# The tail of the last self-attention batch: rows dealt anew, and output projection, moments and first shift moved into the block before

## The edit

The last batch's steps go to 22 instead of 19. Its row units are dealt by a table (cumulative, in eighths of a batch's units) instead of three a step from step 13, and stand behind the step's product with v instead of ahead of it. The last split of the queries moves from step 13 to step 15. The shift of batch 0 is made in steps up to 20, the two halves of the output projection in steps 21 and 22, and residual and moments among the row maxima of step 22. The cross block starts with the store of shift 0; shift 1 is turned behind the first column scores.

```diff
@@ top level, shared by both blocks
+def shift_parts(nc, pool, g, b):
+    nmax, nrest, m_parts = g["nmax"], g["nrest"], g["m_parts"]
+    ch = Steps(pool, g["shift_chain"], b, 4)
...
+def turn_shift(nc, pe, g, b, bank, c0):
+    m_parts, identb = g["m_parts"], g["identb"]
+    pe.wait_ge(g["mparts_ready"], b + 1)
+    for q in range(QT):
+        c = c0 + q * P // 2
+        last = nc.tensor.transpose(bank.ap()[0:PARTS * XH, c:c + P // 2].bitcast(BF16),
+                                   m_parts[:, q, :, :].rearrange("p c h -> p (c h)"), identb[:, :])
+    last.then_inc(g["shift_turned"], 1)
+
+def copy_shift(nc, act, g, b, bank, c0):
+    act.wait_ge(g["shift_turned"], b + 1 + 1)
+    nc.scalar.activation(g["m_T"][:, :], bank.ap()[0:PARTS * XH, c0:c0 + S // 2].bitcast(BF16),
+                         ACT.Copy).then_inc(g["shift_copied"], 1)
@@ self block
-        ROW_STEP = 13
+        ROWS_DONE = {13: 0, 14: 2, 15: 2, 16: 4, 17: 6, 18: 8, 19: 11, 20: 12, 21: 13, 22: 16}
+        LAST_STEP = 22
@@
         def row_units(plan, t):
-            n = ROW_LEAD * plan.rows
-            each = -(-n // (H + 4 - ROW_STEP))
-            return [(j // plan.rows, j % plan.rows) for j in range(each * (t - ROW_STEP), min(each * (t - ROW_STEP + 1), n))
-                    ] if t >= ROW_STEP else []
+            each = plan.rows // 8
+            return [(j // plan.rows, j % plan.rows)
+                    for j in range(each * ROWS_DONE.get(t - 1, 0), each * ROWS_DONE.get(t, 0))]
@@ gpsimd, after the last batch
+            pool.wait_ge(first_rows, 1)
+            shift_parts(nc, pool, g, 0)
@@ scalar, after the last batch
+                copy_shift(nc, act, g, 0, ps2[1], 512)
@@ tensor, def step(pl, plan, t)
+                if t % 4 == 3 and (t >= 7 or not pl.first) and t < H + 4:
+                    pv_four(pl, t - 7)
+                if t == H + 4:
+                    turn_shift(nc, pe, g, 0, ps2[1], 512)
+                if t == H + 5:
+                    pe.wait_ge(z_copied, B * (H // 4))
+                if t >= H + 5:
+                    out_proj(nc, psT, z_T, o_T, t - H - 5).then_inc(o_made, 1)
                 if pl.last:
                     for rb, i in row_units(plan, t):
...
                         row_scores_unit(nc, pe, g, plan, rb, i, row_scores)
-                if t % 4 == 3 and (t >= 7 or not pl.first):
-                    pv_four(pl, t - 7)
@@
-                for t in range(H + 4):
+                for t in range(LAST_STEP + 1):
                     step(Place(B - 1, False, True), plan, t)
@@ vector
+            def last_moments():
+                dve.wait_ge(o_made, 2)
+                nc.vector.tensor_tensor(res[:, :, :], psT[:, 0:S].rearrange("p (q d) -> p q d", q=QT),
+                                        x_n[:, 2 * B - 2:2 * B, :], ALU.add).then_inc(o_out, 1)
+                dve.wait_ge(o_out, 1)
+                moments(nc, Steps(dve, tail_chain, 0, 2), res, stats, mv, var3_ready, passed)
@@
                     if pl.last:
-                        for rb, i in row_units(plan, t):
+                        units = row_units(plan, t)
+                        for n, (rb, i) in enumerate(units):
                             dve.wait_ge(row_scores, rb * plan.rows + i + 1)
                             row_max_unit(nc, g, plan, rb, i, row_max)
+                            if rb == 0 and i == plan.rows - 1:
+                                dve.wait_ge(row_max, plan.rows + 2)
+                                dve.sem_inc(first_rows, 1)
+                            if t == LAST_STEP and n == len(units) // 3 - 1:
+                                last_moments()
@@
-                    if t == (13 if pl.last else 15) and not pl.first:
+                    if t == 15 and not pl.first:
                         dve.wait_ge(proj_dve, pl.emptied("q"))
                         chq.link(nc.vector.tensor_tensor(rot[:, 0, 0:S], rot[:, 0, 0:S], rot[:, 1, 0:S], ALU.add))
@@ cross block, tensor
+                        if u == 0 and first:
+                            turn_shift(nc, pe, g, 1, psx[1], S // 2)
...
-                out_proj(nc, psx[0], z_Ts, o_T, 0).then_inc(o_made, 1)
-                turn_shift(0, psx[1])
-                out_proj(nc, psx[0], z_Ts, o_T, 1).then_inc(o_made, 1)
-
-                pe.wait_ge(shift_copied, 1)
-                turn_shift(1, psx[1], S // 2)
                 pe.wait_ge(ops_loaded, ALL_OPS)
                 bodies(pe, body)
@@ cross block, scalar
+                        if u == 0 and first:
+                            act.wait_ge(shift_loaded, 16 + 1)
+                            copy_shift(nc, act, g, 1, psx[1], S // 2)
...
-                copy_shift(0, psx[1])
-                copy_shift(1, psx[1], S // 2)
@@ cross block, vector
-            dve.wait_ge(o_made, 2)
-            nc.vector.tensor_tensor(res[:, :, :], psx[0][:, 0:S].rearrange("p (q d) -> p q d", q=QT),
-                                    x_n[:, 2 * B - 2:2 * B, :], ALU.add).then_inc(o_out, 1)
-            dve.wait_ge(o_out, 1)
-            moments(nc, Steps(dve, tail_chain, 0, 2), res, stats, mv, var3_ready, passed)
-
             nc.vector.memset(psx[0][:, 0:S], 0.0).then_inc(psum_zeroed, 1)
```

More of the change, by code:

```diff
@@ L176, in build @@
             k_op = sb("k_op", [P, B, XH, SK], BF16, att)
+            nrest = sb("nrest", [P, QT, XH], scope=att)
+            m_parts = sb("m_parts", [P, QT, PARTS, XH], BF16, att)
+            m_T = sb("m_T", [PARTS * XH, S], BF16, att)
+            first_rows = sem("first_rows"); shift_chain = sem("shift_chain"); mparts_ready = sem("mparts_ready")
+            shift_turned = sem("shift_turned"); shift_copied = sem("shift_copied")
+            o_made = sem("o_made"); o_out = sem("o_out"); tail_chain = sem("tail_chain"); var3_ready = sem("var3_ready")
             self_block(nc, locals())
@@ L247, in row_max_unit @@
                             negate=True).then_inc(done, 1)
+def shift_parts(nc, pool, g, b):
+    nmax, nrest, m_parts = g["nmax"], g["nrest"], g["m_parts"]
+    ch = Steps(pool, g["shift_chain"], b, 4)
+    ch.link(nc.gpsimd.tensor_scalar(nrest[:, :, :], nmax[:, b, :, :], SHIFT_MAX, None, ALU.min))
+    ch.link(nc.gpsimd.tensor_copy(m_parts[:, :, 0, :], nrest[:, :, :]))
+    ch.link(nc.gpsimd.tensor_tensor(nrest[:, :, :], nrest[:, :, :], m_parts[:, :, 0, :], ALU.subtract))
+    ch.link(nc.gpsimd.tensor_copy(m_parts[:, :, 1, :], nrest[:, :, :]))
+    nc.gpsimd.tensor_tensor(m_parts[:, :, 2, :], nrest[:, :, :], m_parts[:, :, 1, :],
+                            ALU.subtract).then_inc(g["mparts_ready"], 1)
+    ch.done()
+def turn_shift(nc, pe, g, b, bank, c0):
[10 more added lines that the diff above has]
+                         ACT.Copy).then_inc(g["shift_copied"], 1)
 def self_block(nc, g):
@@ L262, in self_block @@
                        "ops_loaded", "res", "stats", "mv", "rstd"))
-    early_open, row_scores, row_max = g["early_open"], g["row_scores"], g["row_max"]
+    early_open, row_scores, row_max, first_rows = g["early_open"], g["row_scores"], g["row_max"], g["first_rows"]
+    o_made, o_out, tail_chain, var3_ready, shift_turned = (
+        g[k] for k in ("o_made", "o_out", "tail_chain", "var3_ready", "shift_turned"))
     with ExitStack() as st:
@@ L624, in _ @@
             pe.sem_inc(prob_T_ready, 4)
+            pe.sem_inc(shift_turned, 1)
             def y_proj(b, j, bank):
@@ L926, in body @@
                 chq = Steps(dve, dve_q, b - 1, 4)
-                for t in range(H + 4 if pl.last else H):
+                for t in range(LAST_STEP + 1 if pl.last else H):
                     if t < H and t % 4 == 0:
@@ L1279, in cross_and_moe_block @@
      ps, ps2, psx, k_op, q_op, z_Ts, o_T, rot, q_parts, big, res, stats, mv, rstd, ops_loaded, w_loaded,
-     early_open, nmax, row_scores, row_max) = (
+     early_open, nmax, row_scores, row_max, m_T, mparts_ready, shift_turned, shift_copied, o_out, tail_chain,
+     var3_ready) = (
         g[k] for k in ("x_n", "x1b", "x1c", "x1_T", "x2_n", "ident", "identb", "xw_T", "xws_T", "cols", "cols_s",
@@ L1283, in cross_and_moe_block @@
                        "z_T", "o_T", "rot", "q_parts", "big", "res", "stats", "mv", "rstd", "ops_loaded",
-                       "w_loaded", "early_open", "nmax", "row_scores", "row_max"))
+                       "w_loaded", "early_open", "nmax", "row_scores", "row_max", "m_T", "mparts_ready",
+                       "shift_turned", "shift_copied", "o_out", "tail_chain", "var3_ready"))
     with ExitStack() as st:
@@ L1291, in sem @@
             return g["top"].enter_context(nc.semaphore(name))
-        nrest = sb("nrest", [P, QT, XH])
-        m_parts = sb("m_parts", [P, QT, PARTS, XH], BF16)
-        m_T = sb("m_T", [PARTS * XH, S], BF16)
         v_cur = sb("v_cur", [P, KT, XH, XD + 1])
@@ L1312, in cross_and_moe_block @@
         w1_cur = sb("w1_cur", [P, 2, 2, P])
-        o_made = sem("o_made"); o_out = sem("o_out"); var3_ready = sem("var3_ready"); rstd3_ready = sem("rstd3_ready")
```

(27 more changed lines are left out.)

## The program it belongs to

```python
def _L0_attn_ref(x, Q, K, V, O):
    ...
    masked = jnp.where(causal, scores, jnp.float32(-10000000000.0))
    attn = jax.nn.softmax(masked, axis=-1)
    z = jnp.einsum('bnqk,bnkh->bnqh', attn, v)
    z = jnp.transpose(z, (0, 2, 1, 3)).reshape(x.shape[0], s, -1)
    return jnp.einsum('ma,bqa->bqm', O, z)
...
x = _layernorm(x + _L0_attn_ref(x, L0_attn_Q, L0_attn_K, L0_attn_V, L0_attn_O), axis=-1)
x = _layernorm(x + _L0_xattn_ref(x, ctx_1024, ctx_1024, ..., mask_1x1xSxS2_bk1), axis=-1)
x = _layernorm(x + _L0_ffn_ref(x, ...), axis=-1)
```

## Baseline

| what | value |
|---|---|
| time, median of 3 runs | 317.9 us (316.71 to 318.99) |
| profiled execution, its own time | 317.95 us |
| its span | 316.2 us |
| PE busy | 274.4 us, 87% |
| DVE busy | 174.1 us, 55% |
| ACT busy | 162.7 us, 51% |
| POOL busy | 89.7 us, 28% |
| granted TensorE clock, mean | 0.968 |

### One profiled run, no edit

One profiled execution on the slowest core, in us unless ns is written; L12 is line 12 of the kernel. 1 busy time (PEld: TensorE's weight loads), 2 busy tenths in 40 slices (PEclk: granted clock), 3 DMA queues, 4 the chain that ended last, 5 costly groups with the idle time before them and its releaser, 6 DMA issues. The chain is left out here.

```text
span 316.2 us, 7099 instructions
## 1 busy us (share of the span) xinstructions
PE 274.4 (87%) x2200; PEld 206.5 (65%) x2200; DVE 174.1 (55%) x731; ACT 162.7 (51%) x456; POOL 89.7 (28%) x198
## 2 busy tenths in 40 slices
PE   0888899999999999999869479899895999999990
PEld 0865677686867868686767466566563376776690
DVE  0577546476785569476685047564665162333346
ACT  1337776777677676867622023346554643333420
POOL 0013534446343453436330120113233100000003
PEclk9999999999999999999979697999999899999997
DMA  8900100001012100301030001920000000000002
GB/s 222 319 9 11 38 15 0 10 20 35 2 60 50 33 17 0 100 19 34 3 93 10 7 6 39 270 64 6 1 0 7 1 1 2 0 0 2 0 0 66
DMA packets 23373, 12.43 MB, mean 39 GB/s; under 512 B 7362, under 2 KB 23077, under 8 KB 23333
## 3 DMA queue, kind: packets, MB, share of 16 engines
q1 hardware_dynamic: 22082, 11.38, 13.5%
q10 hardware_dynamic: 1254, 0.60, 0.7%
HBM read 10.18 MB, written 1.70 MB: 38 GB/s over the span
## 5 line engine op out<-in xcount | busy, mean ns | idle before, releaser
L488 POOL TENSOR_TENSOR prob<-prob,rinv 128x128 f32<-128x128 f32 x64 | 25.9, 404 | 99.7 <-DVE rinv L850 99.4
L490 POOL TENSOR_TENSOR prob<-prob,rinv 128x256 f32<-128x256 f32 x64 | 39.4, 616 | 0.0
L843 DVE CUSTOM_DVE_ANT_0 prob<-pd,causal 128x128 f32<-128x128 f32 x64 | 18.3, 285 | 33.5 <-PE pd L723 16.3
L629 PE MATMUL ps<-x_T,big 128*128 (+1 forms) x128 | 31.3, 386 | 2.3 <-ACT ctx_T L569 1.2
L541 ACT ACTIVATE prob<-prob,nmax 128x256 f32<-128x256 f32 x64 | 31.9, 498 | 0.0
L548 ACT ACTIVATE prob_T<-px 128x384 f32<-128x384 f32 x32 | 15.7, 490 | 28.3 <-PE px L735 28.2
L539 ACT ACTIVATE prob<-prob,nmax 128x128 f32<-128x128 f32 x64 | 25.3, 395 | 6.2 <-DVE nmax L845 6.2
L1112 PEld LDWEIGHTS pd<-k_op 128*128 128x128 f32 x224 | 26.3, 192 | 3.4 <-issue 2.9
L1217 DVE SCALAR_TENSOR_TENSOR k_op<-pd,comb,k_op 128x128 f32<-128x128 f32 x48 | 13.5, 344 | 26.9 <-PE pd L1112 26.9
L245 DVE TENSOR_REDUCE nmaxx<-ps 128x4 f32<-128x512 f32 x32 | 21.2, 688 | 11.1 <-PE ps L237 9.8
L1465 ACT ACTIVATE probx<-pd 128x1024 f32<-128x1024 f32 x16 | 16.4, 1025 | 20.6 <-PE pd L1563 20.6
(11 more groups left out here) (219 smaller groups left out, 607.4 us busy)
## 6 DMA issues: line engine op xcount, KB each, us to landing
q_op<-q_parts_d SPq DMA_DIRECT2D x12, 192.0 KB
big<-in_L_ffn_w SPq DMA_DIRECT2D x4, 512.0 KB, 7.6
k_op<-k_parts_d SPq DMA_DIRECT2D x36, 32.0 KB
q_parts_d<-q_parts SPq DMA_DIRECT2D x4, 192.0 KB, 1.9
y_T<-in_L_attn_Q SPq DMA_DIRECT2D x2, 256.0 KB, 4.1
z_T<-in_L_attn_K ACTq DMA_DIRECT2D x2, 256.0 KB, 4.8
x_n<-in_x SPq DMA_DIRECT2D x2, 256.0 KB, 6.2
big<-in_L_attn_V SPq DMA_DIRECT2D x1, 512.0 KB, 7.2
```

Source lines behind the costliest of these rows:

```text
L488: nc.gpsimd.tensor_tensor(prob[:, s, 0:P], prob[:, s, 0:P], rinv[:, s, 0:1].broadcast_to((P, P)), ALU.mult)
L490: nc.gpsimd.tensor_tensor(prob[:, s, P:3 * P], prob[:, s, P:3 * P], rinv[:, s, 1:2].broadcast_to((P, S)), ALU.mult).then_inc(prob_ready, 1)
L629: last = nc.tensor.matmul(bank[:, i * S:(i + 1) * S], qk_T[:, 8 * i + j, :], x_T[:, bass.ds(b * S, S)], start=True, stop=True)
```

## On the chip

Slower: a run takes 0.72% more time than it did.

The changed kernel takes 319.73 us (median of 20 runs, 317.74 to 322.39), the kernel before 317.65 us (20 runs, 316.30 to 320.52). The ratio is 1.0072, 95% interval 1.0044 to 1.0100: slower by 0.7%, beyond the upper end of the predicted range.

A forecast was written before the change was run, and what follows sets the result against it. TensorE was taken as the bound only in part, with work handed to and fro and waits at the block change; 5.1 - 1.7 - 1.4 = 2.0 us less gave 315.9 us, range 311.5 to 319.0.

The forecast's parts named there:

- The chain loses the projection: Old block's end to column scores: projection, moments and first shift leave; 10.9 us becomes 5.8, so 5.1 us less.
- The old block ends 1.7 us later: Last self batch: 3.6 us of projection and about 1.6 us of moments enter, partly filling idle time; about 1.7 us later.
- The half clock costs 1.4 us more: Behind the block change: slow clock after the pause falls on column scores, first row scores and transposes; about 1.4 us.
- The cross block and what follows keep their distance: Cross block to the end: it follows at a fixed distance, so all 2.0 us saved reach the end.
- The strongest way to the other side: Old block: dealt rows waiting behind both projections and moments before last two maxima lengthen it 5 us, then 319 us.

## Afterwards

### Why the prediction was wrong

**What was forecast.** A kernel 2.0 us faster, 315.9 us with a range of 311.5 to 319.0; it became 2.1 us slower, 319.73 against 317.65 us, ratio 1.0072 (1.0044 to 1.0100).

**The main cause.** The change takes the output projection away from the place behind the change of blocks. There it had run at TensorE's half clock while the softmax shift was made and stored. With it gone, the half clock falls on work that the chain waits for. In the profiled execution TensorE's pause was 6.81 us, and the granted clock was 0.50 from 180.0 to 190.0 us and again from 195.0 to 197.5 us. The first column scores came 3.95 us earlier (28.80 instead of 32.75 us, counted from the mask of head 12 in the last self batch), but from them to the third shift (the softmax shift of batch 2) it took 18.01 us instead of 13.58. With projection, residual and moments alone put back, and the rest of the change kept, the kernel took 315.82 us (ratio 0.9961, 0.9926 to 0.9996) against the changed kernel's 319.73 (1.0072, 1.0044 to 1.0100): the column scores began at the same time (28.90 us), but at full clock, one of their products taking 0.27 instead of 0.42 us, and the third shift came 3.33 us earlier. That the place of the projection makes the loss is shown by this pair; that it does so through the clock rests on the profiles of single executions and on the clocks below.

The stretch from the first column scores to the query products shows it most steadily. It took 8.78, 8.77 and 8.82 us in three profiles with the projection in the self block (the second with the moments alone put back, the third with two short fillers), 7.37 us in one with a long filler, and 5.88, 5.92 and 6.87 us in the three with the projection at the head of the cross block. The 1.53 us more from there to the third shift stand in the changed kernel's profile alone, 9.23 us against 7.70 or 7.71 in all others: there the clock fell a second time, after TensorE had been busy for 0.95 us between 192.5 and 195.0 us.

Behind the third shift the kernels fall in the same two groups: 117.41, 117.44 and 117.50 us with the projection at the head of the cross block, 118.87 to 120.15 us in the four with it in the self block. In three of these four the clock fell to one half once more, about 20 us into the mixture, on products that took 5.3 instead of 3.6 us. In the fourth, with the moments alone put back, the half clock at the head of the mixture lasted longer. So the change costs half clocks in more than one place; why it also does so in the mixture, where TensorE was busy for 3.77 of the 4.00 us in which it fell (264 to 268 us), no run shows.

Over all executions the mean granted clock agrees. It is 0.9627 in the changed kernel and 0.9725 in 31 executions of the kernel before, in which the time falls by 2.1 us for each 0.01 of clock (slope of a line through time and clock; in the six other kernels it is 1.5 to 3.1 us). By these slopes the difference of 0.0098 is worth 1.4 to 3.0 us, an estimate; the loss is 2.1. At a clock of 0.963 single executions of the kernel before took 320.24, 320.24 and 320.59 us, no less than the changed one's 319.41 to 320.38 us. The changed kernel is at such a clock more often: none of its 20 executions is above 0.968, and 22 of the 31 are.

The Trainium skill, "TensorE: Matmul & The Clock Gate", Part 1: The HAM clock gate, says that the default state is the throttled one and that activity releases it. The traces agree behind the change of blocks: the first work after pauses of 4.2 to 6.8 us ran at 0.50, and in the kernel before the clock was 1.00 from 185.0 us, behind the projection. The fall in the mixture, with TensorE busy for 3.77 of 4.00 us, does not fit so plainly.

**Point by point.**

- *The chain loses the projection, 5.1 us between the old block's end and the column scores.* Right in direction, and too small: 10.94 us became 4.83, 6.11 us less. The store was issued 2.04 us after the block's end, where 3.0 had been taken, and landed in 2.8 us, as forecast.
- *The old block ends 1.7 us later.* Nearly right, 2.16 us, and with some luck, as the two parts had not been measured apart. With the new dealing alone the block ended 2.47 us earlier (19.34 instead of 21.81 us after the mask of head 12), where the forecast implies 3.5 us of gain. Projection and moments put 4.43 us on top (19.54 to 23.97 us), where 5.2 us had been taken; 1.25 us of them went with the moments among the last maxima.
- *The half clock costs 1.4 us more.* This is the step that failed. The mechanism was named, and its size was off: 2.90 us up to the query products, twice the forecast, and 1.53 us more up to the third shift, 4.43 us in the profiled execution. The estimate took the half clock to last as long as it had under the projection, from 177.8 to a little beyond 182.5 us. What now stands behind the pause hands over to other engines and back: TensorE waited 1.39 us for the norm ahead of the transposes at 186.89 us, and the granted clock was 0.50 until 190 us, and 0.50 again from 195.0 us.
- *The cross block and what follows keep their distance, so that the sum holds to the end.* This failed too: 117.41 us behind the third shift became 119.96. 1.69 us of it are the half clock in the mixture, and 1.15 us a longer pause at its head.
- *The strongest way to the other side, a self block longer by 5 us, 319 us.* The time came near it by another road: the block grew by 2.16 us, and the column scores were still 3.95 us earlier than before.
- With the measured terms the same sum is -6.11 + 2.16 + 4.43 = +0.48 us up to the third shift. With the 2.55 us behind it, and 1.07 us that were there before the last batch's tail, that is the 4.1 us between the two profiled executions; between the medians it is 2.1 us.

**What stays open.** The 1.07 us before the last batch's tail need not be the change's: the mask of head 12 starts at 152.46 and 153.85 us in two kernels whose programs are the same up to there, and at 152.46 to 154.69 us in all seven. The pause at the head of the mixture, in which TensorE waits for nothing that the profile shows, was 1.83 us before, 2.98 us in the changed kernel and 3.51 us with the moments put back, but 1.80 to 2.00 us in the four other experiments, three of which hold most of the same code; whether the change has a part in it was not tried. Nor is it shown for a typical execution how its lower clock divides between the cross block's head, the fall at 195.0 us and the mixture. Each profile is one execution, and the changed kernel's (322.08 us) is among its longest.

**What the fillers showed.** A filler is needless work on TensorE in its pause. With eight needless products at the head of the cross block the stretch up to the query products fell from 8.78 to 7.37 us, but the column scores came 1.50 us later, so that nothing was gained there; the kernel took 319.10 us (ratio 1.0034, 0.9997 to 1.0071), not told apart from the changed one. With two fillers that held it up less, eight products behind the last row scores and four at the head of the cross block, it took 318.25 us (ratio 0.9994, 0.9959 to 1.0028), below the changed kernel's interval, with the mean clock at 0.9742: work that computes nothing took back nearly the whole loss. Where it did so is not shown, as in the one profiled execution, the longest of twelve, the half clock stayed until 192.5 us. With the moments alone put back the block was 1.25 us shorter, the clock stayed at 0.9634 and the ratio was 1.0039 (1.0000 to 1.0078), not clear of the changed kernel's. So the fillers show that the half clock matters; what the longer block costs beside it is not shown.

### What to carry to other kernels

Before work is moved out of the place behind a long pause of TensorE, ask what will run there instead: here the projection, hidden behind the store and the change of blocks, took the half clock almost for nothing (column scores at 28.90 against 28.80 us), while scores and products that the chain waits for paid for it. A change of several parts should be taken apart: here the part that looked like preparation (2.47 us earlier end of the block, ratio 0.9935) was the whole gain, and the part that looked like the gain lost more than that. And where a chain shortens in a profile, follow it to the end before adding up: here the loss began right behind the point that was shortened, and a part of it lay 80 us further on.

### What the runs showed of the hardware that was not expected

- The mean granted clock of one kernel is not fixed: single executions of the kernel before range from 0.957 to 0.979 and from 316.32 to 320.59 us, and the longer ones are mostly those with the lower clock. A profile of one execution may be at either end; those of the changed kernel and of the kernel with two short fillers (the longest of twelve) were at the long end.
- How long the half clock stays behind a pause differs much between kernels. In the changed kernel, after 6.81 us of pause, column scores, a wait for the norm, transposes and row scores all ran at 0.50, from the first column scores at 182.33 to 190.0 us. In the profiled execution of the kernel with two short fillers, after 3.00 us of pause, the granted clock was 0.50 from 180.0 to 192.5 us. With the projection put back, 5.91 us of products in one piece after 4.36 us of pause, it was 0.83 in the window from 180.0 and 1.00 from 182.5 us on.
- The granted clock also fell without a pause of TensorE ahead of it. In the mixture of the changed kernel TensorE was busy 4.00 of 4.00 us from 260 to 264 us and 3.77 of 4.00 us from 264 to 268 us, and the clock of the latter window was 0.81, of the next 0.76; two groups of products took 5.32 us. The same products took 3.63 us in the kernel before, where TensorE had been busy no more (3.77 of 4.00 us from 260 to 264 us) and the clock was 1.00. The kernels with the long and with the two short fillers had the same fall there, the three with the projection at the head of the cross block did not.
- The change of blocks has a price of its own. With the projection at the head of the new block TensorE's first work came 3.58 us after the last instruction of the old block in the kernel before (174.27 to 177.85), 3.62 us with the projection put back into the changed kernel (172.86 to 176.48) and 3.81 us with the new dealing alone (173.19 to 177.00). With a filler at the head it was 2.76 us for the long one (176.80 to 179.56) and 2.86 us for the short one (176.64 to 179.50).
